# The tail of an attention and expert kernel: attended rows in dead weight tiles, four heads' rows moved on chip, projection pieces between heads

**Profiler page.** The page is one execution under the profiler, slowest core; times in us unless marked ns, Lnnn a source line. Parts: engine busy times, 40 slices in busy tenths (PEclk is TensorE's granted clock), DMA queues, the critical chain, the costliest instruction groups (busy, mean ns, idle before and its releaser), DMA issues.

```text
span 644.2 us, 17716 instructions
## 1 busy us (share of the span) xinstructions
PE 575.7 (89%) x4728; PEld 398.1 (62%) x4728; DVE 481.1 (75%) x1070; ACT 447.3 (69%) x1049; POOL 259.0 (40%) x632
## 2 busy tenths in 40 slices
PE   1699559688989998999999999999999999999776
PEld 1694228475656666666676676666666766766354
DVE  6997964568686867786888788688867887886347
ACT  2322564458777877797888888788978888887440
POOL 8640000225453444444544453554444444533300
PEclk9759869789997999899999999999999999999798
DMA  8991256453353335343544454344335443420474
GB/s 254 171 256 53 99 169 196 119 135 68 85 102 85 86 86 107 84 89 86 107 96 95 94 112 94 84 96 99 90 86 108 94 111 84 75 59 13 138 249 157
DMA packets 90034, 72.01 MB, mean 112 GB/s; under 512 B 35666, under 2 KB 80404, under 8 KB 90004
## 3 DMA queue, kind: packets, MB, share of 16 engines
q1 hardware_dynamic: 81956, 60.91, 36.2%
q0 software_dynamic: 8048, 10.75, 10.7%
HBM read 48.34 MB, written 23.07 MB: 111 GB/s over the span
## 4 chain that ended last, share of the span: by engine, by line
PE 48%; SPq 23%; DVE 9%; DMA 8%; issue 7%; ACT 3%; POOL 1%; ACTq 0%; POOLq 0%; DVEq 0%
SPq L486 10%; PE PSB L765 6%; PE PSB L862 6%; PE PSB L870 5%; PE PSB L739 5%; PE PSB L827 5%; PE PSB L836 4%; SPq L574 3%; SPq L582 3%; DMA STACKS<-CT 3%; PE PSB L784 3%; PE PSB L761 3%; PE PSB L892 2%; PE PSB L787 2%; PE PSB L735 2%
## 5 line engine op out<-in xcount | busy, mean ns | idle before, releaser
L1322 DVE TENSOR_REDUCE NEGM<-PSB 128x1 f32<-128x1024 f32 (+7 forms) x256 | 191.3, 755 | 93.0 <-PE PSB L739 88.1
L1051 ACT ACTIVATE PB<-PSB 128x128 f32<-128x128 f32 (+7 forms) x256 | 167.0, 654 | 49.8 <-PE PSB L765 47.6
L1042 ACT ACTIVATE PSB<-PSB,NEGM 128x1024 f32<-128x1024 f32 (+7 forms) x256 | 184.7, 722 | 7.4 <-DVE NEGM L1322 6.8
L1328 DVE TENSOR_SCALAR PB<-PB 128x128 f32<-128x128 f32 (+7 forms) x256 | 115.3, 470 | 31.3 <-ACT PB L1051 28.0
L765 PE MATMUL PSB<-STACKS 111*128 111x512 bf16 (+3 forms) x384 | 105.6, 330 | 0.0
L739 PE MATMUL PSB<-STACKS 111*128 111x512 bf16 (+3 forms) x384 | 103.9, 334 | 0.0
L784 PE MATMUL PSB<-PB,VH 128*32 128x256 f32 x640 | 70.9, 398 | 0.2 <-DVE PB L1328 0.2
L761 PE MATMUL PSB<-MK,IDB 128*128 128x128 bf16 x256 | 58.1, 227 | 11.2 <-DMA STACKS<-CT 7.1
L862 PE MATMUL PSB<-XFH,SWH 128*128 128x256 f32 x176 | 65.8, 374 | 0.0
L1638 POOL DMA_INDIRECT moe_rows<-YE,IDX x32 | 53.6, 1674 | 26.6 <-issue 25.6
L787 PE MATMUL PSB<-PB,VH 128*32 128x128 f32 x1024 | 57.0, 280 | 2.3 <-DVE PB L1328 1.5
(11 more groups left out here) (184 smaller groups left out, 1051.5 us busy)
## 6 DMA issues: line engine op xcount, KB each, us to landing
STACKS<-q_parts SPq DMA_DIRECT2D x192, 32.0 KB
STACKS<-k_parts SPq DMA_DIRECT2D x192, 32.0 KB
WGU<-in_L_ffn_w_gate_dram SPq DMA_DIRECT2D x32, 176.0 KB, 2.4
WGU<-in_L_ffn_w_up_dram SPq DMA_DIRECT2D x32, 112.0 KB, 2.6
WDS<-in_L_ffn_w_down_dram SPq DMA_DIRECT2D x32, 112.0 KB, 2.5
q_parts<-PB SPq DMA_DIRECT2D x8, 384.0 KB, 2.6
XN<-in_L_attn_qkv_dram SPq DMA_DIRECT2D x4, 512.0 KB, 5.6
moe_rows<-XN SPq DMA_DIRECT2D x1, 2048.0 KB, 8.7
```

The lines of the kernel that those rows point to most:

```text
L1042: act.activation(sc, sc, ACT.Exp, bias=NEGM[:, par, i:i + 1], accum_out=LSUM[:, par, i:i + 1]).then_inc(exp1_done, 1)
L1051: act.activation(PB[:, k % 2, prob_offset(s):prob_offset(s) + (s + 1) * P], psf[:, base:base + (s + 1) * P], ACT.Exp).then_inc(exp2_done, 1)
L1322: dve.tensor_reduce(NEGM[:, par, i:i + 1], psf[:, base:base + (i + 1) * P], AX_X, ALU.max, negate=True).then_inc(max_ready, 1)
L1328: dve.tensor_scalar(p, p, FLOOR, 0.0, ALU.subtract, ALU.max).then_inc(clamp_done, 1)
```

**Timings so far.**

| What | us |
|---|---|
| median of 3 runs (lowest to highest) | 639.37 (638.32 to 640.13) |
| the profiled execution, its span | 645.81, 644.2 |
| TensorE matmul busy | 575.7 (89%) |
| VectorE busy | 481.1 (75%) |
| ScalarE busy | 447.3 (69%) |
| GpSimd busy | 259.0 (40%) |

**Computes.**

```python
xn = layernorm(x)
s = attention(xn)         # 16 heads of 16, ALiBi bias, causal mask,
                          # softmax with floor 1e-10, then: attended @ out_w.T + out_b
g = silu(ffn(xn))         # xn + top-4-of-32 experts (F=176) + gated shared expert (FS=704)
out = x + s * g
```

**Change tried.** The attended rows are read into the shared expert's weight tiles `SWH` and `SWL`, which are dead after unit 30's share, in four loads of 128 rows that are queued in phase 29 behind the shift's store. Heads 28 to 31 (`DIRECT = 28`) are not stored in HBM; their rows go from `OEV` into the last 64 partitions of the fourth tile. `x` is read back in phase 27 into `XN`, and the expert sums are read into `X` (the tile of `VS`). The pieces of the projection are spread: piece 0 into phase 30, 1 into the beginning of the last head's phase 31, 2 between its steps, 3 and the first half of 4 ahead of its values; the first halves of 5, 6 and 7 run behind the values, and the second halves of 4 to 7 behind the last move. Four of the eight sums with `x` go from VectorE to GpSimd.

```diff
-PROJECT_BANK = [6, 7, 2, 0, 1, 3, 4, 5]
+PROJECT_BANK = [2, 6, 7, 3, 4, 0, 1, 5]
+DIRECT = UNITS - SLOTS
+ADD_ON_POOL = 4
@@ tiles
-        ATTS = stf.rearrange("p (a b s) -> p a b s", b=B, a=KC)
+        ATTS = [[t[:, :, :].rearrange("p a f -> p (a f)").bitcast(F32)[:, c * S:(c + 1) * S] for c in range(KC)]
+                for t in (SWH, SWL)]
@@ sync, phase
                 if exists(it, k - 1):
+                    if isinstance(it, int) and k - 1 == DIRECT:
+                        sp.wait_ge(silu_done, silu(0, UNITS - 2, SB) + 1)
                     store_heads(it, k - 1)
                 if exists(it, k + 1):
                     store_shift(it, k + 1)
-                if isinstance(it, int) and k == UNITS - 2:
-                    sp.wait_ge(p2_ready, (UNITS - 2) * NQ)
-                    for r in range(SLOTS):
-                        sp.wait_ge(o_stored[r], 64 * (H // SLOTS + 1))
-                    load_attended(0)
-                    sp.wait_ge(v_ready, UNITS)
-                    sp.dma_start(X, x_t).then_inc(x_again, 16)
+                if isinstance(it, int) and k == UNITS - SLOTS - 1:
+                    sp.dma_start(XN[:, :, :], x_t).then_inc(x_again, 16)
+                if isinstance(it, int) and k == UNITS - 3:
+                    load_attended()
                 if isinstance(it, int) and k == UNITS - 1:
                     sp.wait_ge(moe_added, 16 * UNITS)
                     sp.wait_ge(shared_added, 16 * (UNITS // SLOTS - 1))
+                    sp.wait_ge(v_ready, UNITS)
...
-                        sp.dma_start(XN[:, 2 * g:2 * g + 2, :], moe_t[:, 2 * g:2 * g + 2, :]).then_inc(moe_loaded[g], 16)
-                if isinstance(it, int) and k == UNITS:
-                    sp.wait_ge(p2_ready, UNITS * NQ)
-                    for r in range(SLOTS):
-                        sp.wait_ge(o_stored[r], 64 * (UNITS // SLOTS + 1))
-                    load_attended(1)
+                        sp.dma_start(X[:, 2 * g:2 * g + 2, :], moe_t[:, 2 * g:2 * g + 2, :]).then_inc(moe_loaded[g], 16)
@@ sync, store_heads
+                if isinstance(it, int) and k >= DIRECT:
+                    p0 = DH * (k % (P // DH))
+                    rows = ATTS[B - 1][KC - 1][p0:p0 + DH, :].rearrange("d (t q) -> d t q", q=P)
+                else:
+                    rows = att_rows[bass.ds(unit(it, k, DH), DH), :].rearrange("d (t q) -> d t q", q=P)
@@ sync
+            def load_attended():
+
+                for r in range(SLOTS):
+                    sp.wait_ge(o_stored[r], 64 * (DIRECT // SLOTS + 1))
+                for n in range(B * KC):
+                    b, c = n // KC, n % KC
+                    rows = P if n < B * KC - 1 else DH * (DIRECT % (P // DH))
+                    sp.dma_start(ATTS[b][c][0:rows, :], att_rows[n * P:n * P + rows, :]).then_inc(att_loaded[n], 16)
@@ tensor
+            def project(g, chunks=range(KC)):
+
+                b = 2 * g // NQ
                 o = PSB[:, PROJECT_BANK[g], :]
+                for c in chunks:
+                    if 2 * g % NQ == 0:
+                        pe.wait_ge(att_loaded[KC * b + c], 16)
+                    if g == NT // 4 and c == KC - 1:
+                        for r in range(SLOTS):
+                            pe.wait_ge(o_stored[r], 64 * (UNITS // SLOTS + 1))
+                    for a in range(2):
+                        tb = (2 * g + a) % NQ
+                        ins = pe.matmul(o[:, a * D:(a + 1) * D], ATTS[b][c][:, tb * P:(tb + 1) * P],
+                                        OWT[:, c, :], start=(c == 0 and a == 0), stop=(c == KC - 1),
+                                        skip_group_check=True)
+                    if c == 0:
+                        add_bias(o, D)
+                if KC - 1 in chunks:
+                    ins.then_inc(fin_mm, 1)
@@ tensor, phase
                     pass2(it, k - 1, 7, exists(it, k + 1))
+                    if isinstance(it, int) and k == UNITS:
+                        pe.wait_ge(exp2_done, UNITS * NQ - 1)
+                        project(3)
+                        project(4, range(1))
                     values(it, k - 1, 0)
+                if is_last(it, k):
+                    pe.wait_ge(ye_ready, UNITS)
+                    pe.wait_ge(shared_out, 2 * (UNITS // SLOTS))
+                    project(1)
                 first(1)
                 second(0)
...
+                if isinstance(it, int) and k == UNITS - 2:
+                    pe.wait_ge(exp1_done, UNITS * NQ)
+                    project(0)
                 if is_last(it, k):
-                    project(0)
+                    project(2)
...
-                if is_last(it, k):
-                    project(1)
...
-                if is_last(it, k):
-                    project(2)
             phases(pe, phase)
-            for g in range(3, NT // 2):
-                project(g)
+            pe.wait_ge(exp2_done, UNITS * NQ)
+            project(5, range(1))
+            project(6, range(1))
+            pe.wait_ge(o_evacuated, UNITS)
+            project(7, range(1))
+            for g in range(NT // 4, NT // 2):
+                project(g, range(1, KC))
@@ vector
+            dve.wait_ge(shared_out, 2 * (UNITS // SLOTS))
+            gate(0)
+            gate(1)
+            product(0)
+            gate(2)
+            product(1)
             dve.wait_ge(moe_loaded[NT // 2 - 1], 16)
             dve.tensor_tensor(zf[:, c], zf[:, c], shf[:, c], ALU.add).then_inc(fin_z, 1)
-            for g in range(NT // 4):
-                gate(g)
-                product(g)
-                if g >= 1:
-                    add_input(g - 1)
+            gate(3)
+            product(2)
             for g in range(NT // 4, NT // 2):
                 gate(g)
-                if g == NT // 4:
-                    add_input(g - 1)
+            product(3)
             for g in range(NT // 4, NT // 2):
                 product(g)
-                add_input(g)
+                if g >= ADD_ON_POOL:
+                    c = slice(512 * g, 512 * (g + 1))
+                    dve.wait_ge(x_again, 16)
+                    dve.wait_ge(fin_product, g + 1)
+                    dve.tensor_tensor(xf[:, c], xf[:, c], ef[:, c], ALU.add).then_inc(fin_out[g], 1)
@@ gpsimd
+            def add_input(g):
+
+                c = slice(512 * g, 512 * (g + 1))
+                xf = XN[:, :, :].rearrange("p t d -> p (t d)")
+                pool.wait_ge(x_again, 16)
+                pool.wait_ge(fin_product, g + 1)
+                pool.tensor_tensor(xf[:, c], xf[:, c], XFT[:, :, :].rearrange("p c n -> p (c n)")[:, c], ALU.add)\
+                    .then_inc(fin_out[g], 1)
+
             phases(pool, phase, 1)
+            for g in range(ADD_ON_POOL):
+                add_input(g)
```

More of the change, by code:

```diff
@@ L318, in build @@
         ye_free = sem("ye_free")
-        att_loaded = [sem(f"att_loaded{b}") for b in range(B)]
+        att_loaded = [sem(f"att_loaded{n}") for n in range(B * KC)]
         x_again = sem("x_again")
@@ L328, in build @@
         fin_e = sem("fin_e")
-        fin_out = sem("fin_out")
+        fin_out = [sem(f"fin_out{g}") for g in range(NT // 2)]
         stored = sem("stored")
@@ L579, in store_heads @@
                 hold(sp, o_evacuated, unit(it, k, 1, 1))
-                rows = att_rows[bass.ds(unit(it, k, DH), DH), :].rearrange("d (t q) -> d t q", q=P)
+                if isinstance(it, int) and k >= DIRECT:
[3 more added lines that the diff above has]
+                    rows = att_rows[bass.ds(unit(it, k, DH), DH), :].rearrange("d (t q) -> d t q", q=P)
                 for c in range(4):
@@ L583, in store_heads @@
                         .then_inc(o_stored[k % SLOTS], 16)
-            def load_attended(b):
-                rows = att_rows[b * D:(b + 1) * D].rearrange("(a p) t -> p a t", p=P)
-                sp.dma_start(ATTS[:, :, b, :], rows).then_inc(att_loaded[b], 16)
+            def load_attended():
[5 more added lines that the diff above has]
+                    sp.dma_start(ATTS[b][c][0:rows, :], att_rows[n * P:n * P + rows, :]).then_inc(att_loaded[n], 16)
             for r in range(SLOTS):
@@ L595, in _ @@
             for g in range(NT // 2):
-                sp.wait_ge(fin_out, g + 1)
-                sp.dma_start(out_t[:, 2 * g:2 * g + 2, :], X[:, 2 * g:2 * g + 2, :]).then_inc(stored, 16)
+                sp.wait_ge(fin_out[g], 1)
+                sp.dma_start(out_t[:, 2 * g:2 * g + 2, :], XN[:, 2 * g:2 * g + 2, :]).then_inc(stored, 16)
             sp.wait_ge(stored, 16 * (NT // 2))
@@ L873, in shared @@
                     ins.then_inc(ready, 1)
[L875 to L882, removed]
-                if g == NT // 4:
-                    pe.wait_ge(o_evacuated, UNITS)
-                if 2 * g % NQ == 0:
-                    pe.wait_ge(att_loaded[2 * g // NQ], 16)
-                o = PSB[:, PROJECT_BANK[g], :]
[L888 to L894, removed]
+            def project(g, chunks=range(KC)):
+                b = 2 * g // NQ
```

(8 more changed lines are left out.)

**After the run.** The kernel now needs 0.61% less time.

Over 20 runs each, the changed kernel's median is 638.23 us and that of the kernel before 642.7 us. The ratio is 0.9939, with a 95% interval of 0.991 to 0.9967: 0.6% faster, about 3.9 us of 642.7. The forecast was 631.5 us (1.2% less), in a range of 627.0 to 636.0 us; the median lies 2.2 us above it. One run of the kernel before took 1068.64 us; slow runs like it are left out of the ratio and its interval, not of the medians. The base had moved too: the three runs known beforehand gave 639.37 us, the 20 runs 3.3 us more.

A forecast was written before the change was run, and what follows sets the result against it. The prediction took VectorE's 21 operations behind the last evacuation as the new limit: 639.4 us, less 5.4 us behind the evacuation and 2.5 us for an earlier evacuation, gives 631.5 us, range 627.0 to 636.0 us.

The forecast's parts named there:

- the vanished load: Behind the last head's evacuation: the second load of attended rows, 5.03 us, goes, as the last four heads move within SBUF.
- VectorE sets the new end: Behind the last evacuation: VectorE's queue becomes the limit, ending 16.9 us after the evacuation, where it was 22.3 us.
- TensorE done 6.6 us after the evacuation: Behind the evacuation: store issue 1.4 us, flight 1.51 us, then second halves of four pieces, about 0.9 us each.
- The time of those 21 operations: VectorE behind the evacuation: eight gates, one sum, eight products, four additions of 0.69 us each, about 14.3 us together.
- The evacuation 2.5 us sooner: Last head: some 4 to 6 us fall away, about 3.3 us of pieces precede its values; 2.5 us net gain.
- 5.4 + 2.5 = 7.9 us: Whole gain: 5.4 us less from the evacuation to the end, plus the evacuation 2.5 us earlier.
- The pieces at the slow rate: Rival, no separate chance: pieces ahead of the last head take 3.75 us each, delaying evacuation 5.4 us or more; 639.4-641 us.
- early loads that cost nothing: Before the tail: the earlier x load and attended loads lie behind the shift stores and should cost nothing.

**Why the prediction was right in direction and wrong in size.**

**The main cause of the gain.** The kernel became faster because the second batch's attended rows (all but those of the last four heads) are read long before the end, which takes their load and the first halves of four projection pieces out of the stretch behind the store of the last head. The stretch from the end of the last head's evacuation to the end of the kernel fell from 22.33 us to 19.10 us; with that load put back behind the last store, and its pieces whole behind it, the stretch was 22.33 us again (639.5 us, ratio to the kernel before 0.996, interval 0.9922 to 0.9997). The prediction named the vanished load, and that held. With the wait a slow clock vanished too: in the kernel before, the first piece after 6.57 us of idle time ran at a granted clock of 0.50 and took 3.75 us, where the next took 1.96 us; in the kernel after, the granted clock stayed at 1.00 until TensorE was done. The other 1.1 us come from the evacuation itself, which starts 18.12 us after the copy of the last head's shift in place of 19.21 us.

**VectorE sets the new end: right.** The prediction put 21 operations of VectorE behind the evacuation as the new limit. It would have TensorE done 6.6 us after the evacuation; TensorE was done 7.7 us after it (at 623.3 us), still 2.7 us before VectorE came to the first product that needs the second halves, so that this miss cost nothing. When the last four heads' rows went through HBM again, so that the second halves of the pieces began 6.8 us after the evacuation in place of 4.0 us, the stretch stayed at 19.17 us. So the move on chip, to which the prediction gave the removal of the second load, brings nothing of its own while VectorE sets the end; it is the early load of the second batch's other twelve heads that pays.

**The time of those 21 operations: the step that failed most.** The prediction priced them at about 0.69 us each, as in the profile before, and took the four additions given to GpSimd as gone. It forecast 16.9 us from the evacuation's end to the kernel's end; it was 19.1 us. While GpSimd adds, VectorE's operations with two inputs in SBUF are held up: gates took 947 ns on average in place of 684, the one sum 1152 in place of 693, additions 833 in place of 688, while products, with one input in PSUM, stayed at 679 ns. With GpSimd's four sums left out all returned to 681 to 692 ns, and the stretch was 15.98 us: 3.1 us less. With the four sums put back on VectorE it was 18.11 us: handing them to GpSimd had cost 1.0 us. VectorE's busy time over the whole kernel says the same: 480.3 us after the change, 477.1 us with GpSimd's sums left out, 480.1 us with the four sums on VectorE itself. The rest of the estimate was about 0.9 us too long (16.9 against 15.98 us without the holding up), so that the miss in this term is 2.2 us.

The Trainium skill, "SBUF — State Buffer", section "Who interferes with whom", says that a VectorE instruction with two SBUF inputs contends with a GpSimd instruction that reads SBUF, because its second input comes through a read interface that the two share. By that rule the gates, sums and additions are held up and the products are not, and the trace agrees, with 947 against 679 ns. The runs here show that GpSimd's sums are what holds VectorE up; that it is the read interface is the page's account, and no run here parts it from another shared way.

**The evacuation 2.5 us sooner: wrongly counted, it was 1.1 us, and that by luck.** The prediction took 4 to 6 us off the last head's second pass, put one piece ahead of that pass without a price, put 3.3 us of pieces ahead of the values, and counted 2.5 us net. The second pass took 6.6 us (602.78 to 609.42) in place of 11.2 us (607.59 to 618.83), 4.6 us less and within the guess, and the pieces ahead of the values took 3.2 us (609.67 to 612.90). But the piece ahead of the second pass took 2.05 us (600.73 to 602.78), and with it these terms put the evacuation 0.7 us later, not 2.5 us sooner. It came 1.1 us sooner because the values of the head before, which the prediction did not name, took 1.67 us in place of 3.14 us (TensorE's granted clock was 1.00 there in place of 0.50) and began 0.2 us sooner. About 0.8 us of the 4.6 us have the same source: the first steps of the second pass ran at 0.50 before (2.44 us, to 610.03) and at 1.00 after (1.68 us, to 604.46). In the 3.2 us ahead of the copy of the last shift TensorE had been busy for 1.12 us in the kernel before, and for 2.93 us in the kernel after, which runs the first projection piece there. All the kernels of the experiments keep that piece and kept 1.00; none takes it out, so that this piece held the clock up is not shown.

With the pieces ahead of the values moved behind them the evacuation started 15.78 us after the copy, 2.3 us sooner, and the end followed by 2.0 us, since VectorE then waited 1.68 us for the last load of the expert sums. So the pieces put ahead of the last head's values cost most of what the shorter second pass gave.

**The sum.** From the copy of the last shift to the end 42.0 us became 37.7 us: 4.3 us, where 5.4 + 2.5 = 7.9 us were forecast. Of the missing 3.6 us, 2.2 us lie behind the evacuation (3.1 us of VectorE held up, less the 0.9 us that the estimate had too much) and 1.4 us in the evacuation.

**The pieces at the slow rate, and early loads that cost nothing.** The slow rate of 3.75 us a piece, feared as the way to no gain, did not come: the piece and a half ahead of the values took 3.2 us, at a granted clock of 1.00. The early loads were harmless as forecast: the first piece ran without a wait, and the copy of the last shift came 11.8 us after the one before it (585.19 to 597.00), against 11.6 us before (590.58 to 602.18).

**The range.** The range was built on 639.4 us, the median of three runs; over 20 runs the kernel before took 642.7 us. Nineteen of its 20 runs lie between 637.68 and 648.31 us, and the two traces lie 5.2 us apart at the copy of the last shift already. The gain alone, 0.6% against 1.2% forecast, is what the steps above explain; the base explains 3.3 us of the median.

**What to carry to other kernels.**

When work moves from a busy engine to an idle one, ask whether the two slow each other: compare the mean time of the same form before and after, parted by where the inputs lie, as a group that reads PSUM serves as the control. When a load is taken off the end, find the queue that sets the end next, and whether the last part of the way (here the on-chip move) still lies on it. Work set into a gap ahead of the last dependency must be shorter than the gap, or it is paid at the end, and each piece of it needs a price in the sum. Before a time that was read in the kernel before is used for the kernel after, look at the clock that was granted there. Measure such tails from a common mark inside the trace when whole runs differ by more than the change.

**What the runs showed of the hardware that was not expected.**

- GpSimd's additions of 128x512 float32 took 1.26 to 1.71 us, against 0.69 us on VectorE, and while they ran a gate of 0.68 us took up to 1.75 us. Four of them, 2.49 us of work on VectorE, lengthened VectorE's other work by 3.1 us.
- The four moves of one head's rows (16 KB each) took SyncE's queue longer to issue into SBUF than into HBM: 2.53 us against 1.74 us in the last head. The profile of the kernel after, SyncE's queue:

```profile
615.70 2.53 SPq L589 DMA_DIRECT2D SWL<-OEV  x4
```

and of the kernel with the last heads through HBM:

```profile
614.02 1.74 SPq L591 DMA_DIRECT2D att_rows<-OEV  x4
...
616.93 0.52 SPq L568 DMA_DIRECT2D SWL<-att_rows  x1
```

- After an idle time of 3.90 us of TensorE 16 matmuls took 5.38 us, at a mean granted clock of 0.68; after 1.05 us the same 16 took 3.69 us, at 1.00.
